# Row minimum of the eight-head layers in two operations of 512 columns

### Which function is being tuned?

```python
# first layer (L0): eight heads, with a bias from the adjacency
bias = jnp.where(adj > 0, 0.1 * adj * adj, -jnp.inf)[:, None]
scores = jnp.einsum('bhqd,bhkd->bhqk', q, k) / np.sqrt(HD) + bias
attn = jax.nn.softmax(scores, axis=-1)
out = jnp.einsum('bhqk,bhkd->bhqd', attn, v)
# then the output projection, the residual and an MLP
...
# last layer (L3): eight heads, with a mask
scores = jnp.einsum('bnhd,bmhd->bhnm', q, k) * scale
scores = jnp.where((adj == 0)[:, None, :, :], -jnp.inf, scores)
attn = jax.nn.softmax(scores, axis=-1)
h = jnp.einsum('bhnm,bmhd->bnhd', attn, v).reshape(b, n, d) @ Wo + bo
# then the residual and a layer norm
```

### What was edited?

The one operation of 1024 columns becomes two of 512. The second one starts from the minimum that the first has written, so it waits for the first. Each counts a semaphore of its own, and the score product of each half now waits for the operation that read that half two items earlier, where before both halves waited for the one operation.

```diff
+        s_first_min = m.sem("first_min")
...
                     tile, head = place(item)
-                    if item >= 2:
-
-                        pe.wait_ge(s_min, item - 1)
                     if item % GROUP_ITEMS < GROUP:
 
                         for which in ("k", "q"):
                             pe.wait_ge(s_moved[which][head % GROUP], 16 * MOVES * (item // GROUP_ITEMS + 1))
                     for n in range(HALVES):
+                        if item >= 2:
+
+                            pe.wait_ge(s_first_min if n == 0 else s_min, item - 1)
                         op = nc.tensor.matmul(scores[item % 2][:, n * BANK:(n + 1) * BANK],
...
-                    nc.vector.tensor_tensor_reduce(
-                        out=probs[:, item % RING, :], in0=scores[item % 2][:], in1=penalty[:, tile, :],
-                        scale=1.0, scalar=3.0e38, op0=ALU.add, op1=ALU.min,
-                        accum_out=row_min[:, head:head + 1]).then_inc(s_min, 1)
+                    smallest = row_min[:, head:head + 1]
+                    for n in range(HALVES):
+                        cols = slice(n * BANK, (n + 1) * BANK)
+                        if n:
+                            dve.wait_ge(s_first_min, item + 1)
+                        nc.vector.tensor_tensor_reduce(
+                            out=probs[:, item % RING, cols], in0=scores[item % 2][:, cols],
+                            in1=penalty[:, tile, cols], scale=1.0, scalar=smallest if n else 3.0e38,
+                            op0=ALU.add, op1=ALU.min, accum_out=smallest).then_inc(s_min if n else s_first_min, 1)
```

### Where does the old version spend its time?

How to read it: one execution, slowest core, us unless ns; L and a number is a source line. 1 busy time by engine, 2 the same in 40 slices (tenths; PEclk the granted TensorE clock), 3 DMA queues, 4 the chain that set the end, 5 groups by cost and what they waited for, 6 DMA issues and landing times. The chain is left out here.

```text
span 4117.2 us, 100927 instructions
## 1 busy us (share of the span) xinstructions
PE 3870.8 (94%) x39024; PEld 3364.9 (82%) x39024; DVE 3081.7 (75%) x6318; ACT 2683.7 (65%) x5110; POOL 1833.8 (45%) x1378
## 2 busy tenths in 40 slices
PE   6999999999995999879999999997899999999997
PEld 4788888888884888769989898986788888888886
DVE  4787888888884666646666666665688888888887
ACT  3898998998993222223333333332789989999996
POOL 6648548547620111146666666663232133133121
PEclk9999999999997999989999999998999999999999
DMA  4323324333321111123333333332434243333320
GB/s 130 78 72 102 101 74 104 99 82 98 89 49 52 40 44 42 58 91 102 98 94 98 94 98 94 98 89 78 118 99 103 75 111 92 92 91 94 87 78 27
DMA packets 193543, 351.15 MB, mean 85 GB/s; under 512 B 29872, under 2 KB 135088, under 8 KB 193072
## 3 DMA queue, kind: packets, MB, share of 16 engines
q1 hardware_dynamic: 191920, 341.56, 30.3%
q10 hardware_dynamic: 1152, 3.15, 0.3%
HBM read 202.00 MB, written 41.94 MB: 59 GB/s over the span
## 5 line engine op out<-in xcount | busy, mean ns | idle before, releaser
L790 DVE CUSTOM_DVE_ANT_0 l_probs<-l_scores,l_penalty 128x1024 f32<-128x1024 f32 x1024 | 1238.1, 1217 | 61.9 <-PE l_turned L650 41.0
L935 ACT ACTIVATE l_probs<-l_probs,l_row_min 128x1024 f32<-128x1024 f32 x1024 | 1187.1, 1159 | 64.8 <-DVE l_row_min L790 47.6
L650 PE MATMUL l_turned<-l_ident,l_probs 128*128 128x128 f32 x8192 | 1089.8, 276 | 15.5 <-DVE l_probs_t L766 8.9
L650 PEld LDWEIGHTS l_turned<-l_ident,l_probs 128*128 128x128 f32 x8192 | 922.0, 141 | 184.4 <-issue 100.0
L766 ACT COPY l_probs_t<-l_turned 128x512 f32<-128x512 f32 x1536 | 848.4, 589 | 72.1 <-PE l_turned L650 71.1
L629 PE MATMUL l_scores<-l_k_stack,l_q_stack 96*128 96x512 f32 x2048 | 704.3, 430 | 34.1 <-DVE l_row_min L790 17.0
L1418 POOL TENSOR_SCALAR l_penalty<-l_adj 128x1024 f32<-128x1024 int32 x128 | 467.4, 3652 | 290.8 <-DVE l_row_min L1587 282.9
L669 PE MATMUL l_summed<-l_probs_t,l_values 128*32 128x128 f32 x16384 | 500.3, 274 | 1.5 <-ACT l_probs_t L766 1.5
L766 DVE COPY l_probs_t<-l_turned 128x512 f32<-128x512 f32 x512 | 352.0, 688 | 185.1 <-PE l_turned L650 182.0
L229 POOL TENSOR_SCALAR l_moments<-l_moments 128x1 f32<-128x1 f32 x256 | 81.7, 319 | 907.2 <-DVE l_moments L224 906.5
L1548 ACT ACTIVATE l_probs<-l_probs,l_row_min 128x1024 f32<-128x1024 f32 x128 | 147.4, 1151 | 495.6 <-DVE l_row_min L1587 495.6
(11 more groups left out here) (207 smaller groups left out, 7954.0 us busy)
## 6 DMA issues: line engine op xcount, KB each, us to landing
l_penalty<-adj SPq DMA_DIRECT2D x128, 512.0 KB, 3.7
l_adj<-adj SPq DMA_DIRECT2D x128, 512.0 KB, 3.8
l_k_stack<-l_part_high SPq DMA_DIRECT2D x256, 128.0 KB, 2.4
l_q_stack<-l_part_high SPq DMA_DIRECT2D x240, 128.0 KB, 2.4
l_k_stack<-l_part_low SPq DMA_DIRECT2D x128, 128.0 KB, 2.4
l_x_in<-after SPq DMA_DIRECT2D x16, 1024.0 KB, 6.8
after<-l_result SPq DMA_DIRECT2D x128, 128.0 KB, 3.8
l_q_stack<-l_part_low SPq DMA_DIRECT2D x120, 128.0 KB, 2.4
```

The costliest lines, as they stand in the source:

```text
L650: op = nc.tensor.transpose(turned[half % 2][:, j * P:(j + 1) * P], probs[:, item % RING, k * P:(k + 1) * P], ident[:])
L790: nc.vector.tensor_tensor_reduce(out=probs[:, item % RING, :], in0=scores[item % 2][:], in1=penalty[:, tile, :], scale=1.0, scalar=3.0e38, ...
L935: nc.scalar.activation(probs[:, item % RING, :], probs[:, item % RING, :], ACT.Exp, bias=row_min[:, head:head + 1], scale=-1.0, accum_out= ...
```

### What were the times without the change?

| what | value |
|---|---|
| time, median of 3 runs | 4125.43 us (4118.53 to 4125.69) |
| the profiled execution | 4118.98 us, span 4117.2 us |
| granted TensorE clock, mean | 0.975 |
| PE busy | 3870.8 us (94%) |
| PEld busy | 3364.9 us (82%) |
| DVE busy | 3081.7 us (75%) |
| ACT busy | 2683.7 us (65%) |
| POOL busy | 1833.8 us (45%) |
| DVE L790, the minimum, x1024 | 1238.1 us, 1217 ns each |
| ACT L935, the exponential, x1024 | 1187.1 us, 1159 ns each |
| PE L629, the score products, x2048 | 704.3 us, 430 ns each |

### Did it help?

Change in run time: +2.5%.

| | before | after |
|---|---|---|
| time, median | 4123.66 us (4118.53 to 4125.69, 4 runs) | 4225.41 us (4219.22 to 4233.43, 4 runs) |
| ratio, 95% interval | | 1.025 [1.023, 1.027] |
| start of the single-head layers' first minimum, profiled run | 1803.7 us | 1877.9 us |
| span of the profiled run | 4117.2 us | 4224.5 us |

The kernel became 102 us slower. Of the 107 us between the two profiled spans, 74 arose ahead of the single-head layers, in the first eight-head layer (its last minimum ends at 1269.1 us before and at 1343.9 us after), and 33 behind that point, in the last. The single-head stage kept its length (2837.5 - 1804.3 = 1033.2 us from its first to its last read of a minimum before, 2912.3 - 1878.5 = 1033.8 us after).

The account below looks back on a forecast made before the run. TensorE was taken as the tightest engine in the eight-head layers, busy for 889.46 and 894.55 of 900 us. Added VectorE time of 92 us less 27 us for earlier score products gave +65 us: 4190 us, range 4105 to 4265 us.

Parts of the forecast that it names:

- the sum: Over the 1024 items, 92 us of added VectorE time less 27 us from earlier score products: +65 us, so 4190 us.
- The pair's extra hold: On VectorE, two operations take 1.40 us per item against 1.14 us for one: 0.26 us more per item.
- How much of it reaches the end: Eight-head layers: half of VectorE's idle time absorbs added work; stretches grow by 25 and 44 us, 92 us for 1024 items.
- The later minimum: Each item's last minimum comes later and delays the exponential behind it; no size was given.
- The release of the first half: Score products' first halves start earlier, returning about a third of their 85.3 us wait for the row minimum: 27 us.
- The split between the layers: Eight-head layers: 900 us stretches grow by 25 us in the first and 44 us in the last.
- The way to the other side: VectorE's idle time absorbs all 100 us and early score products return some 60 us: 4065 us; faster by over 0.2%: 0.16.

### Why was the prediction right, and where it missed?

The main cause of the 102 us is that two operations of 512 columns hold VectorE 0.25 us longer than one of 1024 columns for each of the 1024 items (one head of one tile of 128 query rows each), and that the row minimum is complete by that much later. Both parts were reproduced in the kernel before, without the pair, by one more VectorE operation of 0.25 us for each item that works on a place of its own and that nothing else needs. Behind each minimum it took the kernel from 4119.7 to 4175.6 us: 56 us for VectorE's time alone. Ahead of each minimum it took the kernel to 4221.4 us, 103 us above the kernel before, which is nearly the time of the changed kernel. So 47 us more are the price of the later minimum, with all that follows from it.

| step | us |
|---|---|
| VectorE's time (extra operation behind the minimum) | +56 |
| the later minimum (the same operation ahead of it), with the stalls behind GpSimd | +47 |
| what else the pair does (two operations, both halves of a score product released by the second, 126, less the two above) | +23 |
| release of the first half by the first operation (changed kernel, 102, less the 126) | -24 |

Each total is known to 7 or 8 us to either side, so each difference of two totals to about 10.

Where the loss lies, from one profiled run of each, against the kernel before:

| kernel | up to the single-head layers | behind that point |
|---|---|---|
| extra operation behind the minimum | +35 | +21 |
| extra operation ahead of the minimum | +67 | +34 |
| changed kernel | +74 | +33 |
| changed kernel, a VectorE copy issued as a reduction (below) | +44 | +37 |

Point by point:

- **Direction and size.** 4190 us was predicted, with 4105 to 4265 as the range, and a slower kernel at 0.72; it was 4225.4 us, 102 us above the kernel before instead of the 65 us of the sum. The sum came this near partly by luck: one term was 36 us too large, and 70 us of loss (47 and 23) had no term.
- **The pair's extra hold** was put at 0.26 us, from the pair of the single-head layers. In place it was 1.39 - 1.14 = 0.25 us. Right.
- **How much of it reaches the end** was put at 92 us, with half of VectorE's idle time able to absorb. The extra operation behind the minimum added 256 us of work and cost 56 us. The engine absorbed more than was granted, so this term was too large by 36 us.
- **The later minimum** was named in one sentence and got no price. It was the term that failed: 47 us. In the first layer the exponential's wait for the minimum rose from 14.7 us to 43.4 us in 900 us; with the extra operation it was 14.9 us behind the minimum and 38.4 us ahead of it. That the score products' whole wait for the minimum was only 85.3 us over the run had suggested a short chain, but this was the wait at the old timing, not at the new one.
- **The release of the first half** was credited with 27 us. With it undone alone, so that both halves of a score product wait for the second operation, the kernel took 4246.0 us instead of 4225.4, so it returns 21 to 25 us. The size is right, the ground for it was not: it was taken as a third of the 85.3 us of before, and of these only 17.0 us were waits of the products themselves, the rest of their weight loads. The release pays out of a wait that the pair first makes longer: 180.1 us with one release, 131.3 us with the release in halves.
- **The split between the layers** was put at 25 us per 900 us in the first and 44 in the last, because VectorE had more idle time in the first. It was 74 us in the whole first layer and 33 us in the last. The extra operation behind the minimum already cost more in the first layer (35 against 21 us), so the first layer had less room than its idle time promised; why is not shown. The rest was not foreseen: VectorE's copy of the inverse row sums now stands behind GpSimd's long operation more often and longer. In 900 us of the first layer its mean went from 554 to 919 ns. With this copy issued as a reduction, which takes 419 to 422 ns everywhere, the changed kernel took 4196.3 us, and all of the gain lay in the first layer (the single-head layers begin at 1847.4 instead of 1877.9 us); the kernel before had nothing to gain from it (4118.2 against 4119.7 us). These stalls came with the extra operation ahead of the minimum too (876 ns) and not with the one behind it (530 ns), so they are a part of the 47 us, and so are the dips of TensorE's granted clock that come with them (0.97 in 7 of 17 windows of 60 us with the operation ahead, 1.00 in all 17 with it behind). How large a part is open, as no run had the extra operation ahead of the minimum together with the reduction. By layer, moving the operation ahead cost 32 us in the first, with the stalls, and 13 us in the last, where the copy takes 0.37 us on average (0.38 us in the kernel before); so the 13 us are the later minimum with next to no stalls, and the stalls can be a good part of the 32 us.
- **The way to the other side**, the idle time absorbing everything and the score products starting early, didn't come about: their wait for the minimum, with that of their weight loads, rose from 85.3 to 131.3 us, as each minimum ends later and the second half waits for it.

With VectorE's copies of transposed values cut to 128 columns in both kernels, the pair cost 41 us instead of 102. This cut gave VectorE room and also removed the long copies behind GpSimd (498 ns on average instead of 919), so it says that both together are worth 61 us and doesn't part them.

The 23 us that are left between the extra operation ahead of the minimum and the pair with one release were not isolated. The pair stands idle in itself between its two operations for 12.7 us of 900 us in the first layer, which may be part of it; no run tested that.

### What carries over to other kernels?

Splitting an operation so that half of a buffer comes free early pays with the fixed part of a second operation on the same engine, and with a result that is complete later; compare this with the wait for the buffer (here 102 us of loss with the release returning 21 to 25 us). In this kernel VectorE's idle time absorbed extra work behind a result far better than ahead of it: the same 0.25 us cost 56 us behind the minimum and 103 us ahead of it (21 and 34 us in the last layer, where the copy behind GpSimd stalls little), so a term for the delay of the result belongs in the sum, apart from that for the engine's load. And where two engines run in step, ask which operation of one will now meet which of the other.

### What did the runs show of the hardware?

**VectorE's plain copy waits for GpSimd.** An SBUF to SBUF copy of 128 x 256 values with a median of 0.295 us took 2.42 us when it started 0.12 us after a GpSimd operation of 2.38 us, and ended 0.16 us after it; the same work as a reduction took 419 to 422 ns in all 128 places. The Trainium skill, SBUF — State Buffer, section "Who interferes with whom", says that VectorE and GpSimd share a port pair which one of them holds for a whole instruction, that copies can enter the modes that need it and that a reduction on trn2 can't. Both traces agree, with the 2.42 us and the 422 ns.

**Reciprocal is dear for each column.** 30 columns took 335 ns and 88 took 697 ns, some 6.2 ns for each column more, while a whole copy of 512 columns from PSUM took 687 ns.

**A busy share near 100% hid room on TensorE.** With VectorE's copies cut, the kernel before went from 4117.7 to 4092.3 us, although TensorE had already been busy for 889.46 of 900 us in the first layer. Busy time stayed at 888.56 us, but 11143 matmuls fell into it instead of 11009. A part of it shows in the score products, whose mean went from 427 to 422 ns (434 ns in the changed kernel), at a granted clock of 1.00 in both; so busy time here is no fixed amount for the same work.

**The clock fell behind a pair of stalls.** In the changed kernel TensorE was busy for 3.03 and 3.37 us of two windows of 5 us that lie 20 us apart, and in the window behind the second the granted clock was 0.66, so at 1.2 GHz for part of it. From 240 to 1260 us it was 0.97 in 6 of the 17 windows of 60 us, and 1.00 in all of them in the kernel before and in the changed kernel with the reduction in place of the long copies.
